# A cross-attention layer with a routed FFN: ranks and slots later, one gate pass, the relu written back into its PSUM bank

### What is the reference?

```python
x = x + xattn(layernorm(x), ctx, ctx, mask, WQ, bQ, WK, bK, WV, bV, WO, bO)   # 8 x 512 x 256, 64 keys, 16 heads of 16
x = x + ffn(layernorm(x), ...)

def ffn(x, gate_w, w1, b1, w2, b2, sw1, sb1, sw2, sb2):       # hidden 1024, 2 experts
    top1 = argmax(softmax(x @ gate_w.T))
    masked = x[None] * one_hot(top1).T[:, :, None]
    h = relu(einsum('end,edh->enh', masked, w1) + b1[:, None])
    routed = (einsum('enh,ehd->end', h, w2) + b2[:, None]).sum(0)
    return routed + relu(x @ sw1 + sb1) @ sw2 + sb2
```

### What was edited?

The gate's two passes become one with the difference of the two gate vectors, and its sign is tested. The ranks are computed in bank 2, later in TensorE's order, and the slots later in VectorE's. ScalarE applies the relu twice: once into the high half in SBUF, and once from the PSUM bank back into it. VectorE makes no cast any more; it subtracts the high half from the bank, which stays taken until then. The down product waits for each chunk's low half as it comes to it.

```diff
...
@@ -154,7 +155,7 @@
         rv, rt = sb("rv", [P, TB]), sb("rt", [P, TB])
         mx = sb("mx", [P, 2, H])
         rec = sb("rec", [P, 2, H])
-        gsc = sb("gsc", [P, TB, E])
+        gsc = sb("gsc", [P, TB])
         sel = sb("sel", [P, TB + 1], BF16)
         R = sb("R", [P, TB + 1], BF16)
         rsum = sb("rsum", [P, 1])
...
@@ -483,9 +484,10 @@
 
             def hidden(f, c, routed=False, n=S):
                 act.wait_ge(s["t_up"], f * 8 + c + 1)
-                if c >= 2:
-                    act.wait_ge(s["v_hl"], f * 8 + c - 1)
-                a.activation(hf[:, c % 2, 0:n], ps[:, up_bank(c, routed), 0:n], ACT.Relu, bias=b1_cur[:, c:c + 1]).then_inc(s["a_hf"], 1)
+                up_out = ps[:, up_bank(c, routed), 0:n]
+                a.activation(hh[:, c, 0:n], up_out, ACT.Relu, bias=b1_cur[:, c:c + 1]).then_inc(s["a_hh"], 1)
+                act.wait_ge(s["a_hh"], f * 8 + c + 1)
+                a.activation(up_out, up_out, ACT.Relu, bias=b1_cur[:, c:c + 1]).then_inc(s["a_hf"], 1)
 
             def attention(b, first, last):
                 f = b - 1
@@ -695,19 +697,17 @@
                     v.tensor_scalar(row[:, i, 0:C], X[:, bass.ds(b * TB + i, 1), :].rearrange("p a c -> p (a c)"),
                                     mvB[:, i, 0:1], rsB[:, i:i + 1], ALU.subtract, ALU.mult).then_inc(s["v_row"], 1)
 
-            def gate(b, e):
+            def gate(b):
 
                 dve.wait_ge(s["v_row"], b * 4 + 4)
                 for i in range(TB):
-                    if e > 0:
-                        dve.wait_ge(s["v_gate"], b * 8 + i + 1)
-                    v.tensor_tensor_reduce(out=Zn[:, i, :], in0=row[:, i, 0:C], in1=gw_b[:, e, :], scale=1.0, scalar=0.0,
-                                           op0=ALU.mult, op1=ALU.add, accum_out=gsc[:, i, e:e + 1]).then_inc(s["v_gate"], 1)
+                    v.tensor_tensor_reduce(out=Zn[:, i, :], in0=row[:, i, 0:C], in1=gd[:], scale=1.0, scalar=0.0,
+                                           op0=ALU.mult, op1=ALU.add, accum_out=gsc[:, i:i + 1]).then_inc(s["v_gate"], 1)
 
             def choose(b):
 
-                dve.wait_ge(s["v_gate"], b * 8 + 8)
-                v.tensor_tensor(sel[:, 0:TB], gsc[:, :, 1], gsc[:, :, 0], ALU.is_gt).then_inc(s["v_sel"], 1)
+                dve.wait_ge(s["v_gate"], b * 4 + 4)
+                v.tensor_scalar(sel[:, 0:TB], gsc[:], 0.0, None, ALU.is_gt).then_inc(s["v_sel"], 1)
 
             def slots(f):
 
@@ -728,11 +728,9 @@
                     dve.wait_ge(s["a_x2h"], f * 2 + k + 1)
                     v.tensor_tensor(x2l[:, k, :], A[k], x2h[:, k, :].bitcast(F32), ALU.subtract).then_inc(s["v_x2l"], 1)
 
-            def hidden_split(f, c, n=S):
+            def hidden_split(f, c, n=S, routed=False):
                 dve.wait_ge(s["a_hf"], f * 8 + c + 1)
-                v.tensor_copy(hh[:, c, 0:n], hf[:, c % 2, 0:n]).then_inc(s["v_hh"], 1)
-                dve.wait_ge(s["v_hh"], f * 8 + c + 1)
-                v.tensor_tensor(hl[:, c, 0:n], hf[:, c % 2, 0:n], hh[:, c, 0:n].bitcast(F32), ALU.subtract).then_inc(s["v_hl"], 1)
+                v.tensor_tensor(hl[:, c, 0:n], ps[:, up_bank(c, routed), 0:n], hh[:, c, 0:n].bitcast(F32), ALU.subtract).then_inc(s["v_hl"], 1)
 
             def shared_out(f, d):
                 dve.wait_ge(s["t_down"], f * 4 + d + 1)
@@ -758,11 +756,10 @@
                 if not first:
                     hidden_split(f, 0)
                     hidden_split(f, 1)
-                    gate(f, 0)
+                    gate(f)
                 masked_max(b, 2, first)
                 if not first:
                     hidden_split(f, 2)
-                    gate(f, 1)
                     choose(f)
                 normalise(b, 0)
                 if not first:
@@ -770,13 +767,13 @@
                 masked_max(b, 3, first)
                 if not first:
                     hidden_split(f, 4)
-                    slots(f)
                     hidden_split(f, 5)
                 normalise(b, 1)
                 if not last:
                     norm1_stats(b + 1)
                 if not first:
                     hidden_split(f, 6)
+                    slots(f)
                     normalise(b, 2)
                 if first:
                     norm1_root(1)
@@ -851,8 +848,10 @@
             dve.wait_ge(s["d_vec"], 5 * 16)
             v.tensor_scalar(rb1[:], b1_c[:], 0.0, None, ALU.max).then_inc(s["v_rb1"], 1)
 
+            v.tensor_tensor(gd[:], gw_b[:, 1, :], gw_b[:, 0, :], ALU.subtract).then_inc(s["v_gd"], 1)
             v.tensor_tensor(crow_cur[:], crow_cur[:], crow[:, 0, :], ALU.add).then_inc(s["v_cvec"], 1)
             dve.wait_ge(s["v_cvec"], 1)
+            dve.wait_ge(s["v_gd"], 1)
             v.tensor_tensor(crow_cur[:], crow_cur[:], crow[:, 1, :], ALU.add).then_inc(s["v_cvec"], 1)
             dve.wait_ge(s["v_cvec"], 2)
             dve.wait_ge(s["p_vz"], 3)
@@ -870,9 +869,8 @@
             with dve.Fori(1, B - 1) as b:
                 attention(b, False, False)
             attention(B - 1, False, True)
-            gate(B - 1, 0)
             ffn_in_low(B - 1)
-            gate(B - 1, 1)
+            gate(B - 1)
             choose(B - 1)
             hidden_split(B - 1, 0)
             hidden_split(B - 1, 1)
@@ -918,7 +916,7 @@
 
             def routed(t, odd, last):
                 for c in range(HC):
-                    hidden_split(t + B, c, HALF if last else S)
+                    hidden_split(t + B, c, HALF if last else S, True)
                 if not last:
                     ffn_in_low(t + (B + 1))
                 dve.wait_ge(s["p_rgc"], t + 3)
@@ -945,6 +943,8 @@
                 pe.wait_ge(s["v_xh"], b + 1)
                 if not first:
                     pe.wait_ge(s["v_min"], b * 4)
+                    if not isinstance(b, int) or b > 1:
+                        pe.wait_ge(s["v_slot"], b - 1)
                 for k in range(KC):
                     for i in range(TB):
                         last = T.transpose(Sb[:, k, P * i:P * i + P], xh[:, i, P * k:P * k + P], ident[:])
@@ -1009,8 +1009,6 @@
                 if i == 0 and first:
                     pe.wait_ge(s["p_kb"], 2)
                     pe.wait_ge(s["v_vb"], 2 * B)
-                if i == 2 and not first:
-                    pe.wait_ge(s["v_slot"], b)
                 for st in range(2):
                     for k in range(KC):
                         for jj in range(2):
@@ -1043,10 +1041,10 @@
                                 n += 1
                     last.then_inc(s["t_wo"], 1)
 
-            def rank(f, normalised):
+            def rank(f, masked):
 
                 pe.wait_ge(s["v_sel"], f + 1)
-                pe.wait_ge(s["v_zn"], normalised)
+                pe.wait_ge(s["v_min"], masked)
                 T.matmul(ranks[:, 0:TB + 1], tri[:], sel[:], start=True, stop=False)
                 T.matmul(ranks[:, 0:TB + 1], ones[:], R[:], start=False, stop=False)
                 for j in range(1, TB + 1):
@@ -1068,11 +1066,11 @@
                 if c == 0:
                     pe.wait_ge(s["a_x2h"], f * 2 + 2)
                 if routed:
-                    pe.wait_ge(s["a_hf"], f * 8 + (c - 3))
+                    pe.wait_ge(s["v_hl"], f * 8 + (c - 3))
                     if c in (2, 3):
                         pe.wait_ge(s["v_y"], f * 4 + (c - 3))
                 elif c >= 2:
-                    pe.wait_ge(s["a_hf"], f * 8 + c - 1)
+                    pe.wait_ge(s["v_hl"], f * 8 + c - 1)
                 n = 0
                 for kind, xx in (("1h", x2h), ("1l", x2h), ("1h", x2l)):
                     for k in range(KC):
@@ -1084,21 +1082,19 @@
                 last.then_inc(s["t_up"], 1)
 
             def down(f, d, at=odd_w, banks=U):
-                if d == 0:
-                    pe.wait_ge(s["v_hl"], f * 8 + 7)
                 if len(banks) == 4:
                     if d < 2:
                         pe.wait_ge(s["v_y"], f * 4 + (d - 3))
                     else:
-                        pe.wait_ge(s["a_hf"], f * 8 + 5 + d)
+                        pe.wait_ge(s["v_hl"], f * 8 + 5 + d)
                 elif d >= 2:
                     pe.wait_ge(s["v_y"], f * 4 + (d - 1))
                 else:
-                    pe.wait_ge(s["a_hf"], f * 8 + 7 + d)
+                    pe.wait_ge(s["v_hl"], f * 8 + 7 + d)
                 n = 0
                 for c in range(HC):
-                    if d == 0 and c == HC - 1:
-                        pe.wait_ge(s["v_hl"], f * 8 + 8)
+                    if d == 0:
+                        pe.wait_ge(s["v_hl"], f * 8 + c + 1)
                     for hid, kind in ((hh, "2h"), (hh, "2l"), (hl, "2h")):
                         last = T.matmul(banks[d % len(banks)][:, 0:C], hid[:, c, P * d:P * d + P], at[kind][:, c, :],
                                         start=(n == 0), stop=(n == 3 * HC - 1))
@@ -1161,13 +1157,13 @@
                 else:
                     up(f, 4)
                     up(f, 5)
```

(9 more changed lines are left out.)

### Where does the old version spend its time?

One profiled execution on the slowest core, in us unless ns is written; L12 is line 12 of the kernel. 1 busy time (PEld: TensorE's weight loads), 2 busy tenths in 40 slices (PEclk: granted clock), 3 DMA queues, 4 the chain that ended last, 5 costly groups with the idle time before them and its releaser, 6 DMA issues.

```text
span 679.5 us, 12226 instructions
## 1 busy us (share of the span) xinstructions
PE 620.1 (91%) x4204; PEld 548.9 (81%) x4204; DVE 553.7 (81%) x1162; ACT 244.0 (36%) x341; POOL 282.6 (42%) x224
## 2 busy tenths in 40 slices
PE   5976889979999989989999999989999999999993
PEld 3775679869879879869979879778888888898793
DVE  4888997997999999997999995976768668768770
ACT  2352332352243252252243242245245235334430
POOL 3364244235136225225136132123675647557471
PEclk9997789998989989997999999999999999999997
DMA  7698100000000000000000000155542551552410
GB/s 248 245 234 196 63 14 20 31 0 31 31 0 31 31 0 31 31 0 31 31 0 31 31 1 32 40 187 218 193 170 101 197 199 56 204 186 98 165 43 13
DMA packets 25782, 58.85 MB, mean 87 GB/s; under 512 B 4704, under 2 KB 16992, under 8 KB 22944
## 3 DMA queue, kind: packets, MB, share of 16 engines
q1 hardware_dynamic: 19568, 44.77, 19.7%
q0 software_dynamic: 4896, 12.87, 5.5%
q10 hardware_dynamic: 1296, 0.93, 0.5%
HBM read 40.27 MB, written 17.60 MB: 85 GB/s over the span
## 4 chain that ended last, share of the span: by engine, by line
PE 58%; DVE 22%; issue 15%; ACT 1%; DMA 1%; DVEq 0%; POOLq 0%; SPq 0%
PE ps L1103 27%; PE ps L1081 10%; DVE hh L733 7%; PE ps L1019 5%; PE ps L1041 4%; DVE SC L654 4%; PE ps L969 3%; DVE Zn L704 3%; DVE hl L735 2%; PE ps L989 2%; PE ps L1002 2%; PE ps L1059 1%; PE ps L950 1%; PE ps L1028 1%; PE ps L1117 1%
## 5 line engine op out<-in xcount | busy, mean ns | idle before, releaser
L488 ACT ACTIVATE hf<-ps,b_cur 128x512 f32<-128x512 f32 (+1 forms) x136 | 91.7, 675 | 180.4 <-PE ps L1081 123.1
L340 POOL TENSOR_TENSOR SC<-SC,mx 128x1024 f32<-128x1024 f32 x32 | 63.2, 1975 | 203.1 <-DVE mx L657 203.1
L735 DVE TENSOR_TENSOR hl<-hf,hh 128x512 fp32r<-128x512 f32 (+1 forms) x136 | 129.0, 949 | 4.7
L1103 PE MATMUL ps<-odd_w2h,hh 128*128 128x256 f32 x384 | 110.3, 287 | 6.1 <-DVE hl L735 6.1
L1103 PE MATMUL ps<-odd_w2h,hl 128*128 128x256 f32 x384 | 107.9, 281 | 0.0
L1103 PE MATMUL ps<-odd_w2l,hh 128*128 128x256 f32 x384 | 107.8, 281 | 0.0
L733 DVE CAST hh<-hf 128x512 fp32r<-128x512 f32 (+1 forms) x136 | 73.5, 541 | 29.9 <-ACT hf L488 29.8
L1103 PEld LDWEIGHTS ps<-odd_w2h,hh 128*128 128x128 f32 x384 | 72.5, 189 | 8.5 <-issue 4.5
L1019 PEld LDWEIGHTS ps<-vcur,PT 128*128 128x128 f32 x512 | 65.3, 204 | 15.6 <-issue 12.0
L1019 PE MATMUL ps<-vcur,PT 128*128 128x34 f32 x512 | 66.5, 288 | 8.7 <-DVE slot_i L722 8.6
L1103 PEld LDWEIGHTS ps<-odd_w2l,hh 128*128 128x128 f32 x384 | 72.5, 189 | 0.3
(11 more groups left out here) (179 smaller groups left out, 1332.1 us busy)
## 6 DMA issues: line engine op xcount, KB each, us to landing
stage<-in_L_ffn_w_dram SPq DMA_DIRECT2D x18, 1024.0 KB, 5.8
sorted_rows<-fill SPq DMA_DIRECT2D x1, 4626.0 KB, 26.1
shared_region<-sorted_rows SPq DMA_DIRECT2D x9, 514.0 KB, 6.2
X<-in_x_dram SPq DMA_DIRECT2D x8, 512.0 KB, 3.8
resid<-X SPq DMA_DIRECT2D x8, 512.0 KB, 2.6
X<-in_L_ffn_w_dram SPq DMA_DIRECT2D x1, 2048.0 KB, 19.0
stage<-in_L_ffn_sw_dram SPq DMA_DIRECT2D x2, 1024.0 KB, 6.1
crow_cur<-crow SPq DMA_DIRECT2D x9, 128.0 KB, 2.0
```

Of the source, the lines that this page charges most:

```text
L340: g.tensor_tensor(sc, sc, mx[:, i % 2, :].unsqueeze(2).broadcast_to([P, H, KEYS]), ALU.subtract).then_inc(s["p_sub"], 1)
L488: a.activation(hf[:, c % 2, 0:n], ps[:, up_bank(c, routed), 0:n], ACT.Relu, bias=b1_cur[:, c:c + 1]).then_inc(s["a_hf"], 1)
L735: v.tensor_tensor(hl[:, c, 0:n], hf[:, c % 2, 0:n], hh[:, c, 0:n].bitcast(F32), ALU.subtract).then_inc(s["v_hl"], 1)
L1103: last = T.matmul(banks[d % len(banks)][:, 0:C], hid[:, c, P * d:P * d + P], at[kind][:, c, :], start=(n == 0), stop=(n == 3 * HC - 1))
```

### How fast was the old version?

| | |
|---|---|
| time, median of 3 runs | 681.43 us (680.95 to 686.31) |
| span of the profiled execution | 679.5 us |
| TensorE matmul busy | 620.1 us (91%) |
| VectorE busy | 553.7 us (81%) |
| ScalarE busy | 244.0 us (36%) |
| GpSimd busy | 282.6 us (42%) |
| relu of one chunk, ScalarE, mean of 136 | 0.675 us |
| one up chunk in a round, 6 matmuls | 1.40 us |
| one values pass, 16 matmuls | 1.71 us |
| one transpose of probabilities, one scores pass | 0.91 us, 0.94 us |
| routed tile: up, transposes, down | 11.21 us, 0.87 us, 11.30 us |

### Did it help?

New time over old: 0.9583, so faster.

The changed kernel takes 653.65 us, the median of 4 runs (652.68 to 655.1), against 681.19 us before (681.3 over the seven runs used in the comparisons further down): a ratio of 0.9583, 95% interval 0.955 to 0.9616. The span of the profiled execution falls from 679.5 to 650.9 us.

| stretch of the span, us | before | after | difference |
|---|---|---|---|
| up to the first x2l | 74.4 | 73.9 | -0.5 |
| seven rounds (attention with the shared FFN) | 358.3 | 337.6 | -20.7 |
| last shared FFN and routed stage | 246.8 | 239.4 | -7.4 |

A forecast was written before the change was run, and what follows sets the result against it. The prediction took VectorE to bound the first half of the seven middle rounds and TensorE the rest; 19 us won in the rounds and 9 us in the routed stage led to 653 us, 640 to 667 in 8 cases of 10.

The forecast's parts named there:

- the first half of a round: Seven middle rounds: VectorE bounds it, the change removes 7.1 us there, TensorE becomes the limit; 2.7 us a round won.
- a new wait of 1.1 us: Shared FFN: the third up chunk waits until VectorE has read the first one's bank; estimated at 1.1 us.
- TensorE's own work: Round's first half: up chunks, transposes of probabilities, scores, values passes and ranks take TensorE 18.2 us.
- the second half: Middle rounds, from the third values passes on: TensorE bounds some 28 us, which the change leaves alone.
- the routed stage: Down starting chunk by chunk removes the wait for the seventh low half: 1.1 us on eight tiles, 9 us.
- the join between the stages: Between the rounds' stage and the routed stage: stays within a microsecond.
- The other side: Shared FFN, two banks: second relu, 0.68 us, on all eight chunks' path, 5.4 us a round, 700 us; slower 0.05.

### Why the time was right and two of its steps were not

**The main cause is VectorE's relief by the relu that ScalarE puts back into the bank.** That part alone, in the kernel before, took it from 681.3 to 657.3 us, 24.0 of the 27.6 us that the whole change brings, and shortened the seven rounds to 337.7 us, as the whole change does (337.6, against 358.3 before). It drops the cast, and it lets the subtraction read one operand from PSUM: 0.69 us in place of 1.34. Casts and subtraction were not tried apart. The order part alone (one gate pass, later ranks and slots, chunk-wise waits of down) took it to 662.1 us, with the rounds at 345.8. The two overlap: each removes TensorE's wait for the slots, and each removes most of the gap in a routed tile. Gate, ranks and slots were not tried one by one.

**Right: the first half of a round.** The forecast had VectorE bound it, and 2.7 us a round to be won until TensorE takes over, with a new wait of 1.1 us until VectorE has read the first up chunk's bank. Measured in the middle rounds: 22.6 us from x2l (the low half of the FFN's input, which starts a round) to the third values pass (of the attention's four products with the values) became 19.9, so 2.7 us, and TensorE waits 0.8 us for that bank. With the order alone, and so without that wait, it took 18.9 us, near the forecast's 18.2 for TensorE's own work. But there VectorE, not relieved, came late for the next batch: TensorE waited up to 2.8 us for its normalised queries (xh), and the middle rounds took 48.7 to 51.4 us against 48.8 with the whole change.

The subtraction was slow because of GpSimd, as the timeline of the kernel before shows:

```profile
236.24 2.02 POOL L340 TENSOR_TENSOR SC<-SC,mx 128x1024 f32<-128x1024 f32 x1 [2.00 <-DVE mx L657]
236.53 2.28 DVE L735 TENSOR_TENSOR hl<-hf,hh 128x512 fp32r<-128x512 f32 x1
```

Both its operands lay in SBUF, and it ended at 238.81, 0.55 us after GpSimd's operation. In the kernel before, the 22 full-size subtractions that began while a GpSimd tensor operation ran took 2.27 us or more, and the other 106 took 0.69 to 0.77. In the changed kernel 23 began that way, and each took 0.69, as here:

```profile
238.13 1.91 POOL L341 TENSOR_TENSOR SC<-SC,mx 128x1024 f32<-128x1024 f32 x1 [3.70 <-DVE mx L659]
239.27 0.69 DVE L733 TENSOR_TENSOR hl<-ps,hh 128x512 fp32r<-128x512 f32 x1 [0.62 <-ACT ps L490]
```

The Trainium skill, page "SBUF — State Buffer", section "SBUF: two separate sides", says that VectorE and GpSimd share one pair of SBUF ports under an exclusive lock, which a VectorE operation needs when it has two SBUF inputs (against a GpSimd operation that reads SBUF) or runs in a two-port mode, and that the loser blocks for the whole instruction. The traces agree: 2.27 us or more behind a GpSimd operation with both inputs in SBUF, 0.69 with one in PSUM.

**Wrong: that the second half, some 28 us, is left alone.** It was wrong twice, and by luck the two errors nearly cancelled. In six rounds TensorE came to the next batch's queries sooner than VectorE, whose inverse root was held up by GpSimd building keys; the half grew from 27.6 to 28.9 us, 8.1 us in all. With the relu alone, where the slots and so the keys come earlier, it took 27.5. A run that only made GpSimd build those keys after that norm shows it: the root fell from 5.2 to 2.3 us, that wait vanished, and the kernel took 637.4 us. On the other side the forecast said nothing of the clock. Before, the granted clock fell to 0.5 once in every round. In four rounds that took 3.4 us while VectorE was the limit, and cost nothing: their first half took 22.6 us, as in middle rounds without a fall there. In three it took 6.8 us right after TensorE had waited 2.1 us for the slots, when TensorE was the limit, and the round took 53.4 to 54.4 us in place of 50.2. Why a round had the one kind or the other is not shown. With the whole change TensorE no longer waits there and the clock stays at 1.00: 3 x 3.2 = 9.6 us. So 7 x 2.7 - 8.1 + 9.6 = 20.4 us, against 20.7 measured and 19 forecast. Undisturbed middle rounds won only 1.4 us each (50.2 to 48.8).

**Right in size, half right in its reason: the routed stage.** The forecast gave 9 us to down starting chunk by chunk instead of waiting for the seventh low half. From the x2l just after the first tile's down has begun to the end, the kernel won 9.5 us. But either part of the change brings most of that without the other. Chunk-wise waits without the relief (the order part alone) won 7.5 us there, and a tile took 23.75 us on the mean of seven. The relief without chunk-wise waits won 5.6 us, and a tile took 23.74. Both together gave 23.46, against 24.57 before (24.4 to 24.9). Before, a cast beside a GpSimd addition took 2.3 us in place of 0.42, VectorE lagged behind the up chunks, and down waited for it: a faster VectorE and a later need cure the same wait. So next to the relief chunk-wise waits gave only 0.27 us a tile, and 1.7 us at the last half tile.

**Missed: the join between the stages.** It was to stay within a microsecond and grew by 2.1 us (40.0 to 42.1 us from the x2l of the last shared FFN to the second one after it). There the shared FFN runs alone with two banks; in the changed kernel's chain an up chunk waits for both relus and the subtraction, the slots come 6.6 us after x2l against 5.4, and the scatter, on which the first routed tile depends, follows them. That is not the whole of it: with the order alone, and so with one relu, the join also grew by 1.8 us, and for that no run shows the cause.

**The other side did not come.** That the second relu would land on the path of every chunk, for 700 us, is refuted: one in place took 0.66 us, and between two up chunks on one bank TensorE has transposes, scores and values. It waited for one bank a round, 0.8 us, and in the chain of the round shown the second relu stands once, at the last chunk, ahead of the late root.

### What carries over to other kernels?

When an operation's mean is twice that of the same shape elsewhere in the trace, look at what GpSimd does beside it: moving one operand to PSUM, or GpSimd's work to another time, can win as much as removing operations; here one more wait on GpSimd won 16 us. When a bound engine is relieved, ask of each later chain on it what now arrives sooner than it does; here a chain of eleven tiny operations became the next limit. Try the parts of a change apart, each in the kernel without the other: in the routed stage either one removed most of the same wait, so undoing only the chunk-wise waits made them look worth 0.27 us a tile, where alone they bring 0.8. A right sum does not prove its terms: the rounds' 20.7 us are three terms of which the forecast had one.

### What did the runs show of the hardware?

- VectorE operations of 128x4 in the inverse root took 0.16 to 0.23 us where no GpSimd tensor operation ran, and up to 1.65 us beside one; those longer than 0.4 us ended within 0.03 us after it. Beside GpSimd's indirect DMA issues, with the keys built later, they took 0.16 to 0.18 us.
- A VectorE subtraction of 128x512 that began while a GpSimd tensor operation ran took 2.27 us or more with both inputs in SBUF, and 0.69 us with one of them in PSUM.
- A relu of 128x512 from a PSUM bank back into the same bank took 0.66 us, one into SBUF 0.69 us.
- TensorE's granted clock fell to 0.5 for 6.8 us behind waits of 2.1 us for the slots in the kernel before, and for 3.4 us just after waits of 2.75 to 2.8 us for xh with the order alone. It stayed at 1.00 after that run's waits of 1.2 and 1.6 us for xh, and from 80 us on through the changed kernel's rounds with waits of 0.8 to 1.3 us. The four falls of 3.4 us in the kernel before began 1.5 to 2.8 us after a wait of 1.2 us for the ranks' input. A fall of 6.8 us cost 3.2 us where TensorE was the limit, one of 3.4 us nothing where VectorE was.
